# Attention with a mixture of experts behind it: probabilities divided by their row sums on VectorE, instead of attended rows multiplied by transposed norms

## The chip, the cores and the metric

The kernel runs on one core of a Trainium2 chip. The core has TensorE (matrix products into PSUM), VectorE, ScalarE and GpSimd (elementwise work; GpSimd doesn't touch PSUM here), SyncE (which issues most DMAs), and SBUF and PSUM as on-chip memories. Each engine works through its own list of instructions in order and waits on semaphores for the others. The metric is the time of one execution on the device, in microseconds; the median of three runs of the kernel before is 633.29 us (632.36 to 633.71).

## The reference, cut to what matters

Eight batches of 256 tokens of width 256. Layer norm, multi-head attention with 16 heads and a compressed key and value, residual, layer norm, a mixture of 8 experts with 2 taken per token and a shared expert, residual. The part that the change touches:

```
scores  = einsum('bthd,bshd->btsh', q, k) * SCALE       # 256 x 256 for each head
weights = softmax(scores, axis=2)                        # exp(scores - max) / sum
attn    = einsum('btsh,bshd->bthd', weights, v)          # attended rows
out     = attn.reshape(b, s, NH * DV) @ Wout
```

All of it is float32. The kernel multiplies Wkv_b into Wq and Wout beforehand, so that a head's value is the latent of 64 columns, and two heads make one tile of 128 attended rows.

## The kernel before, in words

Float32 products are made of three products of rounded halves: each operand is split into a high part (`_hi`, a copy that rounds) and a low part (`_lo`, the difference), and `three` (line 226) issues high x high, high x low and low x high.

The attention runs over 64 pairs of heads (`PAIRS`; eight pairs to a batch). Every engine has a loop over the pair number `g`, written out by hand, in which the steps of several pairs are interleaved, and side work of other batches (layer norms, routing, splitting of weights) is placed by `r = g % 8`. The order in these loops is the order on the engines; nothing is rescheduled.

The way of a head `h = 2g + n`: TensorE's `scores` fill a bank of PSUM; VectorE's `maxima` (L1434) takes the negated maximum of each row; ScalarE's `exps` (L1244) writes the exponentials to `probs` in SBUF and the sum of each row to `rsum`; TensorE's `turn` (L978) transposes `probs`; ScalarE's `probs_hi` and VectorE's `probs_lo` (L299) split the transposed tile out of its bank; TensorE's `attend` multiplies it with the latents. The two heads of a pair add into one half of the bank `ps_o`, `ps_o[:, 0, :]`.

The division by the row sums is done behind `attend`. VectorE's `inverse` (L1441) takes the reciprocals of a pair's sums, two heads at once, and `spread` (L1448) repeats each over 64 columns. TensorE's `norms` (L1004) transposes these two tiles into the other half of `ps_o`; ScalarE's `norm_out` copies them to SBUF; VectorE's `attended` (L1461) multiplies the attended rows in the bank by them into `on`. ScalarE's `attended_hi` and GpSimd's `attended_lo` (L1790) split `on`, and TensorE's `project` multiplies by Wout. `attend` of the next pair waits for the norm copy (`norm_done`), which itself waits for the multiply.

In one turn `g` of the loop VectorE's order is: `query_cos(g + 3)` (L1429), `attended(g - 2)`, `inverse(g)`, the maxima of head 2g + 2, `spread(g)`, both `probs_lo` of pair g - 1, the side work, the maxima of head 2g + 3. TensorE's: scores of head 2g + 2, turn of head 2g - 1, side work, `query(g + 4)`, `norms(g - 1)`, scores of head 2g + 3, `project(g - 3)`, turn of head 2g, attend of both heads of pair g - 1. `turn(2g)` waits for the exponentials of head 2g.

GpSimd's loop holds the rotation of the queries (`rotate`, two `tensor_tensor` of 128x512, L1779 and L1782; the second waits for `query_cos`), `query_lo` (L1786, 128x512, waits for ScalarE's `query_hi`), `attended_lo`, side work, and the scattering of routed rows by DMA (L1801).

Of the kernel before, what the change touches and what calls it, by code (L numbers as in the profile page):

```python
# [5 lines left out]
F32 = mybir.dt.float32  # L6
F32R = mybir.dt.float32r
I32 = mybir.dt.int32
ALU = mybir.AluOpType
ACT = mybir.ActivationFunctionType  # L10
AX = mybir.AxisListType

P = 128
B, S, D = 8, 256, 256
NT = S // P
KD = D // P
NH, DN, DR, DV, RANK = 16, 128, 64, 128, 64
# [3 lines left out]
PAIRS = B * NP  # L21
# [34 lines left out]
def tile(j):  # L56
    return slice(j * P, (j + 1) * P)


class Events:  # L60


    def __init__(self, nc, ctx):
        def sem(name):
# [8 lines left out]

        self.q_full, self.qraw_done, self.qcos_done, self.qrot_part, self.qrot_done, self.qhi_done, self.qlo_done = map(
            sem, ("q_full", "qraw_done", "qcos_done", "qrot_part", "qrot_done", "qhi_done", "qlo_done"))
        self.small_inv, self.rinv_done, self.norm_full, self.norm_done, self.on_done, self.ohi_done, self.olo_done, self.out_done = map(
            sem, ("small_inv", "rinv_done", "norm_full", "norm_done", "on_done", "ohi_done", "olo_done", "out_done"))

        self.s_full, self.max_done, self.exp_done = map(sem, ("s_full", "max_done", "exp_done"))
        self.t_full, self.phi_done, self.plo_done, self.pv_done = map(sem, ("t_full", "phi_done", "plo_done", "pv_done"))  # L80
# [669 lines left out]
def loop(nc, L, d):  # L750
    ev = L.events
    with ExitStack() as ctx:
# [32 lines left out]
        with ExitStack() as attending:  # L785
            def at(name, shape, dt=F32):
                return attending.enter_context(nc.sbuf_tensor(name, shape, dt))

            qswap = [at(f"qswap{n}", [P, 2, S]) for n in range(2)]
            qf = [at(f"qf{n}", [P, 2, S]) for n in range(2)]  # L790
            q_hi, q_lo = ([at(f"q_{x}{n}", [P, 2, S], F32R) for n in range(2)] for x in ("hi", "lo"))
            probs = [at(f"probs{n}", [P, NT, S]) for n in range(3)]
            with ExitStack() as early:
                F = Front(nc, L, lambda name, shape, dt=F32: early.enter_context(nc.sbuf_tensor(name, shape, dt)),
                          lambda name: ctx.enter_context(nc.semaphore(name)))
            pT_hi, pT_lo = ([at(f"pT_{x}{n}", [P, NT, S], F32R) for n in range(3)] for x in ("hi", "lo"))
            rinv_1 = [at(f"rinv_1{n}", [P, NT, 2]) for n in range(2)]
            rinv = [at(f"rinv{n}", [P, NT, 2, RANK]) for n in range(2)]
            norm = at("norm", [P, S])
            on = [at(f"on{n}", [P, S]) for n in range(2)]  # L800
            o_hi, o_lo = ([at(f"o_{x}{n}", [P, S], F32R) for n in range(2)] for x in ("hi", "lo"))


# [54 lines left out]
        def batch(b):  # L858
            return 0 <= b < B

        def pair(g):
            return 0 <= g < PAIRS
# [77 lines left out]
        def _(pe):  # L940
# [29 lines left out]
                last.then_inc(ev.s_full, 1)  # L970

            def turn(h):
                pe.wait_ge(ev.exp_done, h + 1)
                if h >= 2:
                    pe.wait_ge(ev.plo_done, h - 1)
                for c in range(NT):
                    for j in range(NT):
                        last = nc.tensor.transpose(turned[h % 2][:, c, tile(j)], probs[h % 3][:, j, tile(c)], L.ident[:, :])  # L978
                last.then_inc(ev.t_full, 1)

            def attend(h):
                g, n = divmod(h, 2)
                i = g // NP
                pe.wait_ge(ev.plo_done, h + 1)
                if n == 0:
                    pe.wait_ge(ev.norm_done, g + 1)
                if n == 0 and g % NP == 0:
                    pe.wait_ge(ev.kvlo_done, i + 1)
                hi, lo = L.kv_hi[i % 2], L.kv_lo[i % 2]
                wide = "p n c -> p (n c)"  # L990
                last = three(L.ps_o[:, 0, :],
                             [(hi[:, c, half[n], :].rearrange(wide), lo[:, c, half[n], :].rearrange(wide),
                               pT_hi[h % 3][:, c, :], pT_lo[h % 3][:, c, :]) for c in range(NT)], start=n == 0, stop=n == 1, skip=True)
                last.then_inc(ev.pv_done, 1)

            def norms(g):

                if g == 0:
                    pe.wait_ge(F.wlo_done, NH)
                pe.wait_ge(ev.rinv_done, g + 1)  # L1000
                if g >= 1:
                    pe.wait_ge(ev.on_done, g)
                for j in range(NT):
                    last = nc.tensor.transpose(L.ps_o[:, 1, tile(j)], rinv[g % 2][:, j, :, :].rearrange("p n c -> p (n c)"), L.ident[:, :])  # L1004
                last.then_inc(ev.norm_full, 1)

            def project(g):
                i, p = divmod(g, NP)
# [121 lines left out]
            for g in range(PAIRS):  # L1130
# [16 lines left out]
                    logits(i - 1)  # L1147
                if pair(g + 4):
                    query(g + 4)
                if pair(g - 1):  # L1150
                    norms(g - 1)
                if pair(g + 1):
                    scores(2 * (g + 1) + 1)
                if pair(g - 3):
# [5 lines left out]
            turn(HEADS - 1)  # L1160
            gate_up(0, 0)
            project(PAIRS - 3)
            norms(PAIRS - 1)
            attend(HEADS - 2)
            attend(HEADS - 1)
            project(PAIRS - 2)
# [41 lines left out]
            last = ES * B - 1  # L1208
# [11 lines left out]
        def _(act):  # L1220
            copy = lambda out, src: nc.scalar.activation(out, src, ACT.Copy)  # L1221
# [29 lines left out]
                    act.wait_ge(ev.pv_done, h - 2)  # L1251
                copy(pT_hi[h % 3][:, :, :], turned[h % 2][:, :, :]).then_inc(ev.phi_done, 1)

            def norm_out(g):
                act.wait_ge(ev.norm_full, g + 1)
                if g >= 1:
                    act.wait_ge(ev.on_done, g)
                copy(norm[:, :], L.ps_o[:, 1, :]).then_inc(ev.norm_done, 1)

            def attended_hi(g):  # L1260
                act.wait_ge(ev.on_done, g + 1)
                if g >= 2:
                    act.wait_ge(ev.out_done, g - 1)
                copy(o_hi[g % 2][:, :], on[g % 2][:, :]).then_inc(ev.ohi_done, 1)

            def normal_f(b):
                act.wait_ge(ev.rsf_done, b + 1)
# [80 lines left out]
            for g in range(PAIRS):  # L1348
# [7 lines left out]
                    attended_hi(g - 2)  # L1356
                if pair(g + 1):
                    exps(2 * (g + 1))
                if pair(g - 1):
                    norm_out(g - 1)  # L1360
                if r == 4 and batch(i - 1):
                    normal_f(i - 1)
                if r == 0 and i >= 1 and batch(i + 1):
# [13 lines left out]
                probs_hi(2 * g)  # L1377
            probs_hi(HEADS - 1)
            attended_hi(PAIRS - 2)
            norm_out(PAIRS - 1)  # L1380
            silu(0, 0)
            attended_hi(PAIRS - 1)
            unit_hi(0, 0)
# [35 lines left out]
        def _(dve):  # L1419
            vec = nc.vector  # L1420
# [15 lines left out]
            def inverse(g):  # L1436
                p = g % NP
                dve.wait_ge(ev.exp_done, 2 * g + 2)
                if g >= 2:
                    dve.wait_ge(ev.rinv_done, g - 1)  # L1440
                vec.reciprocal(rinv_1[g % 2][:, :, :], rsum[:, 2 * p:2 * p + 2, :].rearrange("p n j -> p j n")).then_inc(ev.small_inv, 1)  # L1441

            def spread(g):

                dve.wait_ge(ev.small_inv, g + 1)
                if g >= 2:
                    dve.wait_ge(ev.norm_full, g - 1)
                vec.tensor_reduce(rinv[g % 2][:, :, :, :].rearrange("p j n c -> p (j n) c"),  # L1448
                                  rinv_1[g % 2][:, :, :].rearrange("p j n -> p (j n)").unsqueeze(2).unsqueeze(3).to_broadcast([P, 2 * NT, RANK, 1]),
                                  AX.X, ALU.max).then_inc(ev.rinv_done, 1)  # L1450

            def probs_lo(h):
                dve.wait_ge(ev.phi_done, h + 1)
                minus_hi(pT_lo[h % 3][:, :, :], turned[h % 2][:, :, :], pT_hi[h % 3][:, :, :]).then_inc(ev.plo_done, 1)

            def attended(g):
                dve.wait_ge(ev.pv_done, 2 * g + 2)
                dve.wait_ge(ev.norm_done, g + 1)
                if g >= 2:
                    dve.wait_ge(ev.olo_done, g - 1)  # L1460
                vec.tensor_tensor(on[g % 2][:, :], L.ps_o[:, 0, :], norm[:, :], ALU.mult).then_inc(ev.on_done, 1)  # L1461

            def residual(b):
                dve.wait_ge(ev.out_done, NP * (b + 1))
# [189 lines left out]
            for g in range(PAIRS):  # L1654
                i, r = divmod(g, NP)
                if pair(g + 3):
                    query_cos(g + 3)
                if pair(g - 2):
                    attended(g - 2)
                inverse(g)  # L1660
                if pair(g + 1):
                    maxima(2 * (g + 1))
                spread(g)
                if pair(g - 1):
                    probs_lo(2 * (g - 1))
                    probs_lo(2 * (g - 1) + 1)
                if r == 2 and batch(i - 1):
                    residual(i - 1)
                if r == 3 and batch(i + 1):
# [24 lines left out]
                    places(i - 2)  # L1694
                if pair(g + 1):
                    maxima(2 * (g + 1) + 1)
            attended(PAIRS - 2)
            probs_lo(HEADS - 2)
            probs_lo(HEADS - 1)
            units(0, 0)  # L1700
            masks(B - 2)
            attended(PAIRS - 1)
            unit_lo(0, 0)
            units(0, 1)
            places(B - 2)
# [62 lines left out]
        def _(pool):  # L1768
            gp = nc.gpsimd
# [15 lines left out]
                pool.wait_ge(ev.qhi_done, g + 1)  # L1785
                gp.tensor_tensor(q_lo[g % 2][:, :, :], qf[g % 2][:, :, :], q_hi[g % 2][:, :, :].bitcast(F32), ALU.subtract).then_inc(ev.qlo_done, 1)  # L1786

            def attended_lo(g):
                pool.wait_ge(ev.ohi_done, g + 1)
                gp.tensor_tensor(o_lo[g % 2][:, :], on[g % 2][:, :], o_hi[g % 2][:, :].bitcast(F32), ALU.subtract).then_inc(ev.olo_done, 1)  # L1790

            def scatter(b, n):

                if n == 0:
# [36 lines left out]
            for g in range(PAIRS):  # L1831
# [8 lines left out]
                    prep_latents(i + 1)  # L1840
                if r == 7 and batch(i + 2):
                    power_a(i + 2)
                if pair(g - 3):
                    attended_lo(g - 3)
                if pair(g + 3):
                    rotate(g + 3)
                if pair(g + 2):
# [4 lines left out]
                    scatter(i - 2, light.index(r))  # L1852
                if r == 0 and batch(i - 3):
                    scatter(i - 3, 3)
            attended_lo(PAIRS - 3)
            attended_lo(PAIRS - 2)
            attended_lo(PAIRS - 1)
            power_f(B - 1)
            for b in (B - 2, B - 1):
                for n in range(TOP * NT):  # L1860
# [34 lines left out]
```

## Time and profile before

| what | us |
|---|---|
| median of 3 runs | 633.29 |
| the profiled execution | 640.3 |
| its span, first to last instruction | 638.6 |
| TensorE busy, matmuls (96% of the span) | 611.4 |
| VectorE busy (74%) | 469.9 |
| ScalarE busy (74%) | 474.8 |
| GpSimd busy (64%) | 410.1 |

The mean granted clock of TensorE was 0.974 of full speed. Busy time is the union of an engine's instructions; as matmuls overlap in the pipeline, a TensorE that is busy throughout needn't be at its peak. In the rows further down, PE is TensorE, PEld its loading of weights, DVE VectorE, ACT ScalarE, POOL GpSimd; L with a number is a line of the kernel. The sum of the page's shares says little by itself, since the front (weights are prepared, some 50 us) and the tail (the experts, from about 470 us on) are other programs than the attention between them.

### The profile page before, as it was taken

How to read it: one execution, taken by the hardware profiler on the slowest of the kernel's cores; microseconds unless marked ns; L12 is line 12 of the kernel's file. 1: busy time of each engine (PE TensorE's matmuls, PEld its weight loads, DVE VectorE, ACT ScalarE, POOL GpSimd, SP SyncE). 2: the span in 40 equal slices, each digit the busy share in tenths (PEclk: the TensorE clock that was granted, in tenths of full speed). 3: DMA queues.
4: the chain of work that ended last, by engine and by line, in shares of the span. 5: the costliest groups of instructions: out<-in, count | busy, mean ns of one | idle time of the engine just before them, and what ended most of it. 6: DMA issues, size and time to landing. Idle time of an engine off the chain costs nothing. (4 is left out here: it accounts for less than half of the span.)

```text
span 638.6 us, 15728 instructions
## 1 busy us (share of the span) xinstructions
PE 611.4 (96%) x4916; PEld 596.4 (93%) x4916; DVE 469.9 (74%) x1406; ACT 474.8 (74%) x1331; POOL 410.1 (64%) x455
## 2 busy tenths in 40 slices
PE   9988999999999999999999999999988889999995
PEld 8878999999999999899999999999978879999994
DVE  6666787877886888778688788778755666666486
ACT  4669899898998989779898898979854335565531
POOL 1466797786897889679789988978603204444500
PEclk9997999999999999999999999999989689999997
DMA  9891000000001001000100100011403055444292
GB/s 254 254 332 29 2 1 3 2 2 34 10 10 42 10 18 44 8 16 5 43 18 10 43 9 19 34 53 43 149 1 133 33 152 166 131 119 133 77 316 87
DMA packets 34024, 45.41 MB, mean 71 GB/s; under 512 B 4056, under 2 KB 29112, under 8 KB 33944
## 3 DMA queue, kind: packets, MB, share of 16 engines
q1 hardware_dynamic: 29160, 34.56, 17.2%
q0 software_dynamic: 3408, 9.34, 4.5%
q8 instruction: 42, 0.69, 0.5%
q10 hardware_dynamic: 1376, 0.50, 0.3%
q14 instruction: 38, 0.31, 0.2%
HBM read 27.57 MB, written 16.82 MB: 70 GB/s over the span
## 5 line engine op out<-in xcount | busy, mean ns | idle before, releaser
L1244 ACT ACTIVATE probs<-ps_s,nmax 128x256 f32<-128x256 f32 x256 | 118.9, 475 | 14.4 <-DVE nmax L1434 14.3
L1779 POOL TENSOR_TENSOR qswap<-qswap,qsin 128x512 f32<-128x512 f32 x64 | 83.2, 1300 | 45.6 <-ACT qswap L1221 45.6
L226 PE MATMUL ps_q<-xa,wq_hi 128*128 128x256 f32 x512 | 101.0, 295 | 4.3 <-DVE qf L1429 4.3
L1434 DVE TENSOR_REDUCE nmax<-ps_s 128x2 f32<-128x512 f32 x128 | 86.9, 679 | 11.1 <-PE ps_s L226 10.6
L1221 ACT ACTIVATE pT_hi<-ps_t 128x512 fp32r<-128x512 f32 x128 | 76.6, 598 | 19.6 <-PE ps_t L978 18.2
L1782 POOL TENSOR_TENSOR qf<-qf,qswap 128x512 f32<-128x512 f32 x64 | 82.7, 1293 | 12.9 <-DVE qf L1429 8.9
L1786 POOL TENSOR_TENSOR q_lo<-qf,q_hi 128x512 fp32r<-128x512 f32 x64 | 83.0, 1297 | 6.7 <-ACT q_hi L1221 6.6
L226 PEld LDWEIGHTS ps_q<-xa,wq_hi 128*128 128x128 f32 x512 | 79.9, 192 | 6.0 <-DVE qf L1429 4.0
L299 DVE TENSOR_TENSOR pT_lo<-ps_t,pT_hi 128x512 fp32r<-128x512 f32 x128 | 81.9, 681 | 0.0
L226 PE MATMUL ps_s<-kT_hi,q_hi 128*128 128x256 f32 x256 | 78.3, 306 | 2.1 <-ACT probs L1244 2.1
L978 PE MATMUL ps_t<-ident,probs 128*128 128x128 f32 x512 | 78.0, 275 | 1.3 <-DVE pT_lo L299 1.2
L226 PE MATMUL ps_o<-pT_hi,kv_hi 128*128 128x256 f32 x256 | 77.3, 302 | 0.8 <-ACT norm L1221 0.8
L1221 ACT ACTIVATE qswap<-ps_q 32x512 f32<-32x512 f32 x128 | 75.5, 590 | 2.3
L1807 POOL DMA_INDIRECT routed_out<-yb,to x39 | 37.4, 959 | 60.1 <-DVE to L1569 57.4
L226 PE MATMUL ps_q<-xa,wq_lo 128*128 128x256 f32 x256 | 73.0, 285 | 0.0
L226 PE MATMUL ps_s<-kT_hi,q_lo 128*128 128x256 f32 x256 | 72.5, 283 | 0.0
L226 PE MATMUL ps_s<-kT_lo,q_hi 128*128 128x256 f32 x256 | 72.3, 282 | 0.0
L226 PE MATMUL ps_o<-pT_hi,kv_lo 128*128 128x256 f32 x256 | 72.0, 281 | 0.0
L226 PE MATMUL ps_o<-pT_lo,kv_hi 128*128 128x256 f32 x256 | 71.9, 281 | 0.0
L978 PEld LDWEIGHTS ps_t<-ident,probs 128*128 128x128 f32 x512 | 60.3, 143 | 1.7 <-issue 1.7
L1790 POOL TENSOR_TENSOR o_lo<-on,o_hi 128x256 fp32r<-128x256 f32 x64 | 47.3, 739 | 20.1 <-ACT o_hi L1221 19.8
L1429 DVE TENSOR_TENSOR qf<-ps_q,qcos 128x512 f32<-128x512 f32 x64 | 43.8, 684 | 14.7 <-ACT qswap L1221 14.6
(337 smaller groups left out, 1924.1 us busy)
## 6 DMA issues: line engine op xcount, KB each, us to landing
xg<-routed_in SPq DMA_DIRECT2D x39, 129.0 KB
normal_turned<-xf SPq DMA_DIRECT2D x8, 512.0 KB, 2.8
wq_raw<-Wq_dram SPq DMA_DIRECT2D x16, 192.0 KB, 4.6
x<-x_dram SPq DMA_DIRECT2D x8, 256.0 KB, 4.9
xa<-normal_turned SPq DMA_DIRECT2D x4, 512.0 KB, 4.8
mgu_hi<-routed_out SPq DMA_DIRECT2D x4, 512.0 KB, 5.2
mgu_lo<-routed_out SPq DMA_DIRECT2D x4, 512.0 KB, 8.0
out_dram<-x SPq DMA_DIRECT2D x8, 256.0 KB, 2.9
```

The costliest lines, as they stand in the source:

```text
L226: last = nc.tensor.matmul(out, stat, mov, start=start and n == 0, stop=stop and n == len(terms) - 1, skip_group_check=skip)
L299: return vec.tensor_tensor(lo, src, hi.bitcast(F32), ALU.subtract)
L978: last = nc.tensor.transpose(turned[h % 2][:, c, tile(j)], probs[h % 3][:, j, tile(c)], L.ident[:, :])
L1221: copy = lambda out, src: nc.scalar.activation(out, src, ACT.Copy)
L1244: last = nc.scalar.activation(probs[h % 3][:, j, :], L.ps_s[h % 2][:, j, :], ACT.Exp, bias=nmax[:, h % NH, j:j + 1], accum_out=rsum[:, h % ...
L1429: vec.tensor_tensor(qf[g % 2][:, :, :], L.ps_q[:, :, :], L.qcos[:, :].unsqueeze(1).to_broadcast([P, 2, S]), ALU.mult).then_inc(ev.qcos_don ...
L1434: vec.tensor_reduce(nmax[:, h % NH, :], L.ps_s[h % 2][:, :, :], AX.X, ALU.max, negate=True).then_inc(ev.max_done, 1)
L1779: gp.tensor_tensor(qs, qs, L.qsin[:, :].unsqueeze(1).to_broadcast([P, 2, S]), ALU.mult).then_inc(ev.qrot_part, 1)
L1782: gp.tensor_tensor(to, to, qs, ALU.add).then_inc(ev.qrot_done, 1)
L1786: gp.tensor_tensor(q_lo[g % 2][:, :, :], qf[g % 2][:, :, :], q_hi[g % 2][:, :, :].bitcast(F32), ALU.subtract).then_inc(ev.qlo_done, 1)
L1790: gp.tensor_tensor(o_lo[g % 2][:, :], on[g % 2][:, :], o_hi[g % 2][:, :].bitcast(F32), ALU.subtract).then_inc(ev.olo_done, 1)
L1807: gp.indirect_dma_start(ys[:, :], bass.IndirectOffsetOnAxis(to[:, j:j + 1], 0), yb[j % 3][:, :], None).then_inc(ev.y_stored[j % 3], 16)
```

## The change

`spread`, `norms` and `norm_out` are gone, with the buffers `rinv`, `norm` and `on`. VectorE's new `scale(h)` multiplies the exponentials of a head, in place in `probs`, by the reciprocals of their row sums: two `tensor_scalar` of 128x256 for each head, four for a pair. `turn` waits for that instead of for the exponentials. `attended_hi` copies straight from the bank, and `attended_lo` is VectorE's: the bank less the high part. `attend` of the next pair waits for that subtraction instead of the norm copy.

```diff
@@ TensorE
             def turn(h):
-                pe.wait_ge(ev.exp_done, h + 1)
+                pe.wait_ge(ev.scaled, h + 1)
...
             def attend(h):
                 pe.wait_ge(ev.plo_done, h + 1)
-                if n == 0:
-                    pe.wait_ge(ev.norm_done, g + 1)
+                if h == 0:
+                    pe.wait_ge(F.wlo_done, NH)
+                if n == 0 and g >= 1:
+                    pe.wait_ge(ev.olo_done, g)
...
-            def norms(g):
...
-                for j in range(NT):
-                    last = nc.tensor.transpose(L.ps_o[:, 1, tile(j)], rinv[g % 2][:, j, :, :].rearrange("p n c -> p (n c)"), L.ident[:, :])
-                last.then_inc(ev.norm_full, 1)
@@ ScalarE
-            def norm_out(g):
...
             def attended_hi(g):
-                act.wait_ge(ev.on_done, g + 1)
+                act.wait_ge(ev.pv_done, 2 * g + 2)
                 if g >= 2:
                     act.wait_ge(ev.out_done, g - 1)
-                copy(o_hi[g % 2][:, :], on[g % 2][:, :]).then_inc(ev.ohi_done, 1)
+                copy(o_hi[g % 2][:, :], L.ps_o[:, 0, :]).then_inc(ev.ohi_done, 1)
@@ VectorE
-            def spread(g):
...
+            def scale(h):
+
+                g, n = divmod(h, 2)
                 dve.wait_ge(ev.small_inv, g + 1)
...
+                for j in range(NT):
+                    last = vec.tensor_scalar(probs[h % 3][:, j, :], probs[h % 3][:, j, :], rinv_1[g % 2][:, j, n:n + 1], None, ALU.mult)
+                last.then_inc(ev.scaled, 1)
...
-            def attended(g):
...
-                vec.tensor_tensor(on[g % 2][:, :], L.ps_o[:, 0, :], norm[:, :], ALU.mult).then_inc(ev.on_done, 1)
+            def attended_lo(g):
+                dve.wait_ge(ev.ohi_done, g + 1)
+                minus_hi(o_lo[g % 2][:, :], L.ps_o[:, 0, :], o_hi[g % 2][:, :]).then_inc(ev.olo_done, 1)
...
-                if pair(g - 2):
-                    attended(g - 2)
                 inverse(g)
                 if pair(g + 1):
                     maxima(2 * (g + 1))
-                spread(g)
+                scale(2 * g)
+                scale(2 * g + 1)
                 if pair(g - 1):
                     probs_lo(2 * (g - 1))
                     probs_lo(2 * (g - 1) + 1)
+                if pair(g - 2):
+                    attended_lo(g - 2)
@@ GpSimd
-            def attended_lo(g):
...
```

## Rows read from the trace of the kernel before

**Rows 1.** Busy time by stretch: us, then each engine's us (instructions), granted clock, DMA share, GB/s.
```profile
105.40:430.40 325.00, 321.21 (x2736) 319.37 (x2735) 256.93 (x735) 283.95 (x795) 270.45 (x283) 0.99 0.06 21
...
309.40:317.90 8.50, 8.16 (x71) 7.92 (x70) 4.85 (x10) 6.50 (x21) 5.44 (x6) 1.00 0.05 19
...
sum 53.80, PE 53.27 PEld 52.95 DVE 42.89 ACT 47.80 POOL 46.15; mean PE 6.66 PEld 6.62 DVE 5.36 ACT 5.97 POOL 5.77
```

**Rows 2.** Timeline of TensorE, one pair: start us, length us, engine, line, operation [idle before].
```profile
318.69 0.38 PE L1004 MATMUL ps_o<-ident,rinv 128*128 128x128 f32 x2
...
319.02 0.28 PE L226 MATMUL ps_s<-kT_lo,q_hi 128*128 128x256 f32 x1
319.14 0.28 PE L226 MATMUL ps_s<-kT_hi,q_lo 128*128 128x256 f32 x1
...
320.67 0.36 PE L226 MATMUL ps_o<-pT_hi,kv_hi 128*128 128x256 f32 x1
```

**Rows 3.** Timeline of VectorE, two pairs.
```profile
301.80 0.42 DVE L1461 TENSOR_TENSOR on<-ps_o,norm 128x256 f32<-128x256 f32 x1 [0.20 <-PE ps_o L226]
302.14 0.17 DVE L1441 RECIPROCAL rinv<-rsum 128x4 f32<-128x4 f32 x1
...
303.12 0.41 DVE L1448 TENSOR_REDUCE rinv<-rinv 128x256 f32<-128x256 f32 x1
...
316.42 0.69 DVE L1429 TENSOR_TENSOR qf<-ps_q,qcos 128x512 f32<-128x512 f32 x1 [1.29 <-ACT qswap L1221]
317.02 0.41 DVE L1461 TENSOR_TENSOR on<-ps_o,norm 128x256 f32<-128x256 f32 x1
317.95 0.18 DVE L1441 RECIPROCAL rinv<-rsum 128x4 f32<-128x4 f32 x1 [0.51 <-ACT probs L1244]
...
318.62 0.41 DVE L1448 TENSOR_REDUCE rinv<-rinv 128x256 f32<-128x256 f32 x1
318.94 1.28 DVE L299 TENSOR_TENSOR pT_lo<-ps_t,pT_hi 128x512 fp32r<-128x512 f32 x2
```

**Rows 4.** Timeline of ScalarE: a head's exponentials, from the first to the last instruction.
```profile
316.90 0.47 ACT L1244 ACTIVATE probs<-ps_s,nmax 128x256 f32<-128x256 f32 x1
...
317.70 0.21 ACT L1244 ACTIVATION_READ_ACCUMULATOR probs<-ps_s,nmax 128x1 f32 x1
```

**Rows 5.** Timeline of GpSimd in the same two pairs.
```profile
303.11 1.30 POOL L1786 TENSOR_TENSOR q_lo<-qf,q_hi 128x512 fp32r<-128x512 f32 x1
...
317.83 1.29 POOL L1782 TENSOR_TENSOR qf<-qf,qswap 128x512 f32<-128x512 f32 x1
319.08 1.29 POOL L1786 TENSOR_TENSOR q_lo<-qf,q_hi 128x512 fp32r<-128x512 f32 x1
```

**Rows 6.** Groups of VectorE by shape: busy us, mean ns | idle before.
```profile
L1549 DVE TENSOR_SCALAR taken<-taken,counts 128x39 f32<-128x39 f32 x1 | 0.2, 239 | 0.0
...
L666 DVE TENSOR_SCALAR turns<-theta 128x64 f32<-128x64 f32 x1 | 0.2, 196 | 0.0
...
L1548 DVE TENSOR_SCALAR first_f<-first_f 128x39 f32<-128x39 f32 x1 | 0.2, 184 | 0.0
```

**Rows 7.** Timelines: one VectorE instruction at two places, and GpSimd at the second.
```profile
157.35 0.18 DVE L1497 TENSOR_SCALAR choice<-rest 128x16 f32<-128x16 f32 x1
...
427.24 1.14 DVE L1497 TENSOR_SCALAR choice<-rest 128x16 f32<-128x16 f32 x1
...
427.06 1.29 POOL L1779 TENSOR_TENSOR qswap<-qswap,qsin 128x512 f32<-128x512 f32 x1
```

**Rows 8.** Timelines of VectorE and GpSimd in the front.
```profile
16.35 0.35 DVE L716 TENSOR_TENSOR wq_lo<-wq_raw,wq_hi 128x128 fp32r<-128x128 f32 x1 [1.06 <-POOL wq_hi L746]
...
16.50 0.36 POOL L746 CAST wq_hi<-wq_raw 128x128 fp32r<-128x128 f32 x1
...
16.62 0.38 DVE L716 TENSOR_TENSOR wq_lo<-wq_raw,wq_hi 128x128 fp32r<-128x128 f32 x1
```

**Rows 9.** A gap on TensorE (timeline), and a stretch behind it (columns of rows 1).
```profile
468.26 1.04 PE L978 MATMUL ps_t<-ident,probs 128*128 128x128 f32 x4 [1.24 <-DVE pT_lo L299]
...
468.30:471.70 3.40, 3.40 (x17) 3.40 (x18) 1.70 (x3) 1.22 (x3) 0.14 (x1) 0.50 0.00 0
```

More of the change, by code:

```diff
@@ L75, in __init__ @@
             sem, ("q_full", "qraw_done", "qcos_done", "qrot_part", "qrot_done", "qhi_done", "qlo_done"))
-        self.small_inv, self.rinv_done, self.norm_full, self.norm_done, self.on_done, self.ohi_done, self.olo_done, self.out_done = map(
-            sem, ("small_inv", "rinv_done", "norm_full", "norm_done", "on_done", "ohi_done", "olo_done", "out_done"))
+        self.small_inv, self.scaled, self.ohi_done, self.olo_done, self.out_done = map(
+            sem, ("small_inv", "scaled", "ohi_done", "olo_done", "out_done"))
         self.s_full, self.max_done, self.exp_done = map(sem, ("s_full", "max_done", "exp_done"))
@@ L797, in loop @@
             rinv_1 = [at(f"rinv_1{n}", [P, NT, 2]) for n in range(2)]
-            rinv = [at(f"rinv{n}", [P, NT, 2, RANK]) for n in range(2)]
-            norm = at("norm", [P, S])
-            on = [at(f"on{n}", [P, S]) for n in range(2)]
             o_hi, o_lo = ([at(f"o_{x}{n}", [P, S], F32R) for n in range(2)] for x in ("hi", "lo"))
@@ L994, in attend @@
                 last.then_inc(ev.pv_done, 1)
-            def norms(g):
[L998 to L1002, printed above, removed]
-                for j in range(NT):
-                    last = nc.tensor.transpose(L.ps_o[:, 1, tile(j)], rinv[g % 2][:, j, :, :].rearrange("p n c -> p (n c)"), L.ident[:, :])
-                last.then_inc(ev.norm_full, 1)
             def project(g):
@@ L1149, in _ @@
                     query(g + 4)
-                if pair(g - 1):
-                    norms(g - 1)
                 if pair(g + 1):
@@ L1162, in _ @@
             project(PAIRS - 3)
-            norms(PAIRS - 1)
             attend(HEADS - 2)
@@ L1252, in probs_hi @@
                 copy(pT_hi[h % 3][:, :, :], turned[h % 2][:, :, :]).then_inc(ev.phi_done, 1)
-            def norm_out(g):
[L1255 to L1258, printed above, removed]
             def attended_hi(g):
-                act.wait_ge(ev.on_done, g + 1)
+                act.wait_ge(ev.pv_done, 2 * g + 2)
                 if g >= 2:
                     act.wait_ge(ev.out_done, g - 1)
-                copy(o_hi[g % 2][:, :], on[g % 2][:, :]).then_inc(ev.ohi_done, 1)
+                copy(o_hi[g % 2][:, :], L.ps_o[:, 0, :]).then_inc(ev.ohi_done, 1)
             def normal_f(b):
@@ L1358, in _ @@
                     exps(2 * (g + 1))
-                if pair(g - 1):
-                    norm_out(g - 1)
                 if r == 4 and batch(i - 1):
@@ L1379, in _ @@
             attended_hi(PAIRS - 2)
-            norm_out(PAIRS - 1)
             silu(0, 0)
@@ L1439, in inverse @@
                 if g >= 2:
-                    dve.wait_ge(ev.rinv_done, g - 1)
+                    dve.wait_ge(ev.scaled, 2 * g - 2)
                 vec.reciprocal(rinv_1[g % 2][:, :, :], rsum[:, 2 * p:2 * p + 2, :].rearrange("p n j -> p j n")).then_inc(ev.small_inv, 1)
-            def spread(g):
+            def scale(h):
+                g, n = divmod(h, 2)
                 dve.wait_ge(ev.small_inv, g + 1)
[L1446 to L1450, printed above, removed]
+                for j in range(NT):
+                    last = vec.tensor_scalar(probs[h % 3][:, j, :], probs[h % 3][:, j, :], rinv_1[g % 2][:, j, n:n + 1], None, ALU.mult)
+                last.then_inc(ev.scaled, 1)
             def probs_lo(h):
@@ L1454, in probs_lo @@
                 minus_hi(pT_lo[h % 3][:, :, :], turned[h % 2][:, :, :], pT_hi[h % 3][:, :, :]).then_inc(ev.plo_done, 1)
-            def attended(g):
[L1457 to L1460, printed above, removed]
-                vec.tensor_tensor(on[g % 2][:, :], L.ps_o[:, 0, :], norm[:, :], ALU.mult).then_inc(ev.on_done, 1)
+            def attended_lo(g):
+                dve.wait_ge(ev.ohi_done, g + 1)
+                minus_hi(o_lo[g % 2][:, :], L.ps_o[:, 0, :], o_hi[g % 2][:, :]).then_inc(ev.olo_done, 1)
             def residual(b):
@@ L1696, in _ @@
                     maxima(2 * (g + 1) + 1)
-            attended(PAIRS - 2)
+            attended_lo(PAIRS - 2)
             probs_lo(HEADS - 2)
@@ L1701, in _ @@
             masks(B - 2)
-            attended(PAIRS - 1)
+            attended_lo(PAIRS - 1)
             unit_lo(0, 0)
@@ L1786, in query_lo @@
                 gp.tensor_tensor(q_lo[g % 2][:, :, :], qf[g % 2][:, :, :], q_hi[g % 2][:, :, :].bitcast(F32), ALU.subtract).then_inc(ev.qlo_done, 1)
-            def attended_lo(g):
-                pool.wait_ge(ev.ohi_done, g + 1)
-                gp.tensor_tensor(o_lo[g % 2][:, :], on[g % 2][:, :], o_hi[g % 2][:, :].bitcast(F32), ALU.subtract).then_inc(ev.olo_done, 1)
             def scatter(b, n):
@@ L1842, in _ @@
                     power_a(i + 2)
-                if pair(g - 3):
-                    attended_lo(g - 3)
                 if pair(g + 3):
@@ L1854, in _ @@
                     scatter(i - 3, 3)
-            attended_lo(PAIRS - 3)
-            attended_lo(PAIRS - 2)
-            attended_lo(PAIRS - 1)
             power_f(B - 1)
```

## The prediction

> **What bounds the kernel now.** I first cut the span into stretches. Between 105.4 and 430.4 us lie 48 pairs of heads, 6.77 us each, and TensorE is busy for 321.21 of these 325 us [rows 1]. Cut at VectorE's reciprocal, the eight pairs of one batch take 53.80 us, of which TensorE is busy 53.27 and VectorE 42.89: TensorE sets the period, and VectorE has 10.91 / 8 = 1.36 us free in a pair [rows 1]. The pairs differ: in one of 8.50 us VectorE is busy only 4.85 [rows 1], so in the shorter ones it has less than the mean left. What counts is VectorE's order inside a pair, and who makes it wait.
>
> Next I read one pair engine by engine [rows 2 to 5]. VectorE: query_cos (316.42), the multiply of the attended rows (317.02), the reciprocal (317.95, after an idle 0.51 for ScalarE's exponentials), maxima, spread (318.62), two probs_lo (from 318.94, 1.28 together). TensorE: the norm transposes at 318.69, attend at 320.67. GpSimd: its long tensor_tensor of 1.29 us nearly end to end, the last from 319.08 to 320.37.
>
> **The change part by part.** Per pair:
>
> *TensorE.* The two norm transposes go. They start at 318.69 and the second score matmul behind them at 319.02; matmuls of the same group follow each other every 0.12, so it would come at 318.81. That is 0.21 a pair [rows 2]; over 62 pairs (the first and the last run beside the front and the tail) 13 us. It is on the path, since TensorE bounds.
>
> *ScalarE.* The norm copy goes (one 128x256 activation) and attended_hi reads the bank instead of SBUF. I cost it at nothing: ScalarE is busy 283.95 of 325 us [rows 1] and loses work.
>
> *GpSimd.* It loses attended_lo, a 128x256 subtract, and may itself be held by a scaling now and then, four times 0.26 at most; it was not the bound (270.45 of 325 [rows 1]) and stays below. Cost: nothing. Without that room its late rotations would hold scores, a pair later.
>
> *VectorE, moved and removed.* Spread goes: from its start to its successor's 0.32. The multiply by the norms goes from the head of the pair and a subtraction of the same shape, with one PSUM operand, comes behind probs_lo: 0.34 against 0.34 (301.80 to 302.14 [rows 3]). But the multiply stood partly in time that VectorE spent waiting anyway: from the start of the exponentials to the reciprocal it is 316.90 to 317.95, 1.05 us [rows 3, 4], and query_cos covers 0.60 of it (316.42 to 317.02). If VectorE is late, exponentials and query_cos both start behind the last maxima, and 0.45 stays idle.
>
> *VectorE, added: four scalings of 128x256, SBUF to SBUF, with a scalar from memory.* The trace has none of that size. 25 columns more (39 to 64) cost 12 ns, and a scalar from memory 55 ns [rows 6]: 196 + 192 x 0.48 + 55 = 0.34 us, less about 0.08 by which VectorE's instructions overlap (spread: 0.41 long, 0.32 from start to start): 0.26. From below 0.20 (no cost for the scalar), from above 0.34, what the 128x256 multiply takes from start to start [rows 3]. I take 0.26: 1.04 for the four. The Trainium skill, VectorE: DVE Perf Modes, section "The TRN2 errata", would give an estimate of (58 + 128) / 0.96 = 194 ns each; by that the forecast falls by some 16 us.
>
> VectorE's work in a pair becomes 5.36 - 0.32 + 1.04 = 6.08, with the idle 0.45 6.53, against a period of 6.73 before. Without anything more that nearly fits.
>
> *VectorE, added: waiting for GpSimd.* Here the trace speaks against the change. A 128x16 tensor_scalar from SBUF to SBUF takes 0.18 us, but 1.14 when a GpSimd tensor_tensor starts 0.18 before it: it ends as that one ends, 428.35 [rows 7]. The four scalings are of this kind. What they replace (tensor_reduce, and a multiply with a PSUM operand) shows no such delay beside the same GpSimd work: spread takes 0.41 under query's second rotation [rows 3, 5]. In an unrelated place GpSimd gets in between two adjacent VectorE instructions: the cast that starts at 16.50, during the first, is through at 16.86, while the second, begun at 16.62, ends at 17.00 [rows 8]. So I read that whichever asks first goes first, and that a run of four can be split.
>
> The Trainium skill, SBUF — State Buffer, section "Who interferes with whom", says just this: one port pair of SBUF is shared by the two engines and is held for a whole instruction, and a tensor_scalar may need it. The trace agrees (1.14 against 0.18).
>
> Now place the scalings. The first would start where spread does, 318.62, inside the rotation's second half (317.83 to 319.12): it waits 0.50. By then q_lo's subtract has asked (319.08) and goes before the second scaling, which waits to 320.37, 1.25 more. The other two find GpSimd free [rows 5]. In the pair at 302 it is much the same: spread at 303.12, q_lo from 303.11 to 304.41, one wait of 1.29 [rows 3, 5]. It isn't chance: the second half of the rotation waits for query_cos, q_lo follows it at once, and reciprocal, maxima and scalings follow query_cos on VectorE. When VectorE falls behind, this phase holds. Bounds of the wait: 0 and 1.8 (0.50 + 1.29). I take 1.2, one q_lo less the 0.1 in which a blocked instruction has its start-up behind it.
>
> Queued behind the scalings are both probs_lo, the new subtraction, the side work (residual, masks, splits) and the second maxima. TensorE waits for them: attend needs probs_lo and now also the subtraction, since the bank that it writes is free only after that (it waited for the norm copy before). In the pair shown, probs_lo would end at about 322.0 and the subtraction at 322.3, where attend now starts at 320.67 [rows 2, 3].
>
> *Sum.* VectorE needs 6.53 + 1.2 = 7.73 in a mean pair; TensorE's 6.73 - 0.21 = 6.52 hides below it, so its saving is not seen. 7.73 - 6.73 = 1.0 a pair, 62 pairs: +62 us. (In the pair of 8.50 VectorE is busy only 4.85 and does not bound, which adds a little to the mean of the maxima; GpSimd's o_lo, which now and then delayed the small VectorE instructions, goes, which takes a little.) The profiled execution took 640.3 us (span 638.6), so 702; the median of the runs is 7.0 lower: 695 us.
>
> **Rivals.**
> 1. *The waits are short.* VectorE keeps its turn through the four scalings, with 0.3 of waiting for the first, or they run at the multiply's rate without needing anything that GpSimd holds (4 x 0.34, also 0.3 more). Then a pair needs 6.53 + 0.3 = 6.83, 1.47 above today's 5.36, and the pairs with little TensorE work get longer, the long ones don't: the batch of rows 1 becomes 42.89 + 8 x 1.47 + 2.0 = 56.6 (the 2.0 because the pair of 8.50 stays at 8.3, where VectorE has 4.85 + 1.47). That is +0.35 a pair, +22 us: 655. For it: no scaling of 256 columns was seen waiting. Against it: the 1.14 and the cast that got in between [rows 7, 8].
> 2. *Faster: TensorE's 0.21 comes through whole.* VectorE has 1.36 us free; it decides as long as what VectorE gets, 0.72 of work and 0.45 of idle time, stays below 1.36 - 0.21, so only with no wait for GpSimd at all: -13 us, 620. For it: TensorE is busy 53.27 of 53.80. Against it: the overlap with q_lo in both pairs read.
> 3. *The clock falls too.* TensorE now idles once a pair, about 1.2 us ahead of attend. After such a gap (1.24 us, ending 468.26) the granted clock was 0.50 from 468.3 to 471.7 [rows 9]. If a third of the pairs lost 1.7 us so, +35: 730. Against it: where TensorE waits, lost clock comes partly out of the waiting.
>
> **How the numbers follow.** Forecast 0.60 (its own range 670 to 726: a wait of 0.8 to 1.7), rival 1 0.20, rival 2 0.13, rival 3 0.07. A measurement of this kernel tells 0.2%, 1.3 us, from no change. Faster 0.13, same 0.03 (between rivals 1 and 2), slower 0.84. The range from 640 to 728 leaves out rival 2 and the upper part of rival 3.
>
> **What would show it.** Right: scalings with a mean well over 0.34 us, many of about 1.3 us that end as q_lo ends; VectorE busy near 7.3 of each 7.7 us; TensorE idle ahead of attend, released by VectorE's subtraction; pairs of about 7.7 us. Rival 1: scalings of 0.3 to 0.4 and q_lo starting late instead. Rival 2: pairs of 6.5 and TensorE as full as now. Rival 3: a granted clock below 0.95 within the pairs. The forecast is wrong if the scalings meet GpSimd and don't wait, or wait and attend still comes on time.

## The result and the profile after

The changed kernel takes 718.34 us (median of 4 runs, 717.19 to 721.3), the kernel before beside it 633.5: a ratio of 1.1315, 95% interval 1.1269 to 1.1361, or 85 us slower. The profiled execution took 717.2 us with a span of 715.4.

First the 48 pairs that answer to the stretch of [rows 1] (columns as there), from the kernel after:

```profile
113.20:502.80 389.60, 339.56 (x2649) 320.86 (x2648) 348.44 (x879) 267.88 (x747) 239.74 (x235) 0.97 0.05 18
```

A pair takes 389.60 / 48 = 8.12 us instead of 6.77. VectorE is now the fuller engine, 348.44 / 48 = 7.26 us of a pair against 5.35 before; TensorE, busy 98.8% of the stretch before, has 87%.

Next the group of the scalings on the page (busy us, mean ns of one | idle before):

```profile
L1424 DVE TENSOR_SCALAR probs<-probs,rinv 128x256 f32<-128x256 f32 x256 | 153.7, 660 | 0.0
```

The shortest of them takes 0.339 us, so 0.32 of the mean 0.66 is something else. One pair of VectorE's timeline and GpSimd's in the same pair show what:

```profile
333.17 0.18 DVE L1417 RECIPROCAL rinv<-rsum 128x4 f32<-128x4 f32 x1 [0.49 <-ACT probs L1229]
333.26 0.66 DVE L1410 TENSOR_REDUCE nmax<-ps_s 128x2 f32<-128x512 f32 x1
333.84 1.48 DVE L1424 TENSOR_SCALAR probs<-probs,rinv 128x256 f32<-128x256 f32 x1
335.24 1.36 DVE L1424 TENSOR_SCALAR probs<-probs,rinv 128x256 f32<-128x256 f32 x1
336.52 0.34 DVE L1424 TENSOR_SCALAR probs<-probs,rinv 128x256 f32<-128x256 f32 x1
336.78 0.34 DVE L1424 TENSOR_SCALAR probs<-probs,rinv 128x256 f32<-128x256 f32 x1
337.04 1.28 DVE L299 TENSOR_TENSOR pT_lo<-ps_t,pT_hi 128x512 fp32r<-128x512 f32 x2
338.24 0.41 DVE L299 TENSOR_TENSOR o_lo<-ps_o,o_hi 128x256 fp32r<-128x256 f32 x1
```

```profile
332.48 1.31 POOL L1752 TENSOR_TENSOR qswap<-qswap,qsin 128x512 f32<-128x512 f32 x1
333.87 1.29 POOL L1755 TENSOR_TENSOR qf<-qf,qswap 128x512 f32<-128x512 f32 x1
335.12 1.32 POOL L1759 TENSOR_TENSOR q_lo<-qf,q_hi 128x512 fp32r<-128x512 f32 x1
```

The first scaling ends at 335.31, 0.15 after the rotation's second step (335.16); the second at 336.60, 0.16 after q_lo (336.44). The third and fourth, with GpSimd idle, take 0.34. In [rows 3] the stretch from the spread to the first probs_lo is 0.32 us; here it is 3.20.

This pair is one of the worst: in 11 of the 64 the four scalings wait for more than 1.8 us together, in the median pair for 1.16. A common pair has one long wait, of the second scaling:

```profile
318.37 0.41 DVE L1424 TENSOR_SCALAR probs<-probs,rinv 128x256 f32<-128x256 f32 x1
318.70 1.38 DVE L1424 TENSOR_SCALAR probs<-probs,rinv 128x256 f32<-128x256 f32 x1
317.35 1.28 POOL L1755 TENSOR_TENSOR qf<-qf,qswap 128x512 f32<-128x512 f32 x1 [2.00 <-DVE qf L1405]
318.59 1.34 POOL L1759 TENSOR_TENSOR q_lo<-qf,q_hi 128x512 fp32r<-128x512 f32 x1
```

The first ends 0.15 behind the rotation's second step, with little lost; q_lo has begun meanwhile, and the second ends 0.15 behind it. Of the 256 scalings 89 take over 0.5 us; 86 of these end 0.15 us behind the rotation's second step (24) or behind q_lo (62), and in 48 of the 64 pairs it is the second scaling that waits for q_lo.

Then TensorE's timeline behind the first of these pairs, and who waited for whom in the 48 pairs (us in total, times, longest), TensorE first and then VectorE:

```profile
335.63 0.28 PE L226 MATMUL ps_y<-wo_hi,o_lo 128*128 128x256 f32 x1
337.87 0.63 PE L975 MATMUL ps_t<-ident,probs 128*128 128x128 f32 x4 [1.95 <-DVE pT_lo L299]
338.80 0.36 PE L226 MATMUL ps_o<-pT_hi,kv_hi 128*128 128x256 f32 x1 [0.30 <-DVE o_lo L299]
```

```profile
PE ps_t L975 <- DVE pT_lo L299: 31.9, 27, 2.0
PE ps_o L226 <- DVE o_lo L299: 9.6, 32, 0.3
```

```profile
DVE rinv L1417 <- ACT probs L1229: 26.1, 49, 0.8
DVE qf L1405 <- ACT qswap L1206: 7.8, 6, 1.3
DVE nmax L1410 <- PE ps_s L226: 4.5, 7, 0.9
```

TensorE is released first by probs_lo, at the turn of the next head, which needs the bank that probs_lo reads, and only then by the subtraction, at attend.

### The profile page after: what moved, and what is told of

The parts are those of the page before. It is cut to its first block and busy times, and to the rows that moved or that the text cites. A ratio compares the mean times of both kernels' runs of the same rounds, so it can differ in the third digit from the quotient of the medians.

```text
span 715.4 us, 15283 instructions
## 1 busy us (share of the span) xinstructions
PE 628.7 (88%) x4788; PEld 592.4 (83%) x4788; DVE 587.2 (82%) x1598; ACT 454.5 (64%) x1267; POOL 368.2 (51%) x391
## 5 line engine op out<-in xcount | busy, mean ns | idle before, releaser
L1424 DVE TENSOR_SCALAR probs<-probs,rinv 128x256 f32<-128x256 f32 x256 | 153.7, 660 | 0.0
L975 PE MATMUL ps_t<-ident,probs 128*128 128x128 f32 x512 | 81.3, 283 | 46.7 <-DVE pT_lo L299 46.4
L226 PE MATMUL ps_o<-pT_hi,kv_hi 128*128 128x256 f32 x256 | 79.4, 310 | 14.7 <-DVE o_lo L299 12.8
L1759 POOL TENSOR_TENSOR q_lo<-qf,q_hi 128x512 fp32r<-128x512 f32 x64 | 85.1, 1329 | 8.3 <-ACT q_hi L1206 8.2
L226 PE MATMUL ps_s<-kT_hi,q_hi 128*128 128x256 f32 x256 | 75.2, 294 | 2.2 <-ACT probs L1229 2.1
L226 PE MATMUL ps_o<-pT_hi,kv_lo 128*128 128x256 f32 x256 | 74.8, 292 | 0.0
L226 PE MATMUL ps_s<-kT_hi,q_lo 128*128 128x256 f32 x256 | 74.5, 291 | 0.0
L226 PE MATMUL ps_o<-pT_lo,kv_hi 128*128 128x256 f32 x256 | 74.5, 291 | 0.0
L226 PE MATMUL ps_s<-kT_lo,q_hi 128*128 128x256 f32 x256 | 74.3, 290 | 0.0
L226 PEld LDWEIGHTS ps_o<-pT_hi,kv_hi 128*128 128x128 f32 x256 | 50.6, 198 | 27.0 <-DVE pT_lo L299 25.1
```

Source lines behind the costliest of these rows:

```text
L226: last = nc.tensor.matmul(out, stat, mov, start=start and n == 0, stop=stop and n == len(terms) - 1, skip_group_check=skip)
L1424: last = vec.tensor_scalar(probs[h % 3][:, j, :], probs[h % 3][:, j, :], rinv_1[g % 2][:, j, n:n + 1], None, ALU.mult)
```

## Experiments

The theory was that VectorE sets the pace because its scalings wait for GpSimd. The rivals: VectorE simply has too much work or too long a chain with ScalarE; or any place in the pair would meet GpSimd; or TensorE is still on the path.

**gp_tiny and gp_tiny_before: take the suspected partner away.** GpSimd's three long instructions cut to 2 columns (the low parts of the query are set to zero once), in the changed kernel and, as control, in the kernel before:

```diff
-gp.tensor_tensor(to, to, qs, ALU.add)
+gp.tensor_tensor(to[:, :, 0:1], to[:, :, 0:1], qs[:, :, 0:1], ALU.add)
...
-gp.tensor_tensor(q_lo[g % 2][:, :, :], qf[g % 2][:, :, :], ...
+gp.tensor_tensor(q_lo[g % 2][:, :, 0:1], qf[g % 2][:, :, 0:1], ...
```

> The changed kernel, with GpSimd's three long instructions of a pair (both steps of the rotation, the low part of the query) cut to 2 columns each; the rest of the rotation and of the low part is left out. Theory (the scalings wait for GpSimd, 1.28 us a pair): all four scalings take 0.34, VectorE's busy time falls from 7.26 to about 6.0 a pair, and the time falls by 64 x 1.28 = 82 us to 636 (625 to 650). Rival (VectorE has too much work of its own, or its chain with ScalarE sets the pace; a wait that goes is replaced by the next one): the time stays above 690.

> Control: the kernel before, with the same three GpSimd instructions cut to 2 columns. Theory: GpSimd is not on the path there and nothing of weight waits for it, so 633 within 5 us. Rival (GpSimd's own length is on the path of the scores): it falls by 10 us or more, and gp_tiny has to be read against this run.

Measured: 633.16 us, ratio to the kernel before 0.9942 (0.9908 to 0.9976), and for the control 631.66, 0.9938 (0.9905 to 0.997). The stretch of the 48 pairs in gp_tiny:

```profile
104.40:425.40 321.00, 314.52 (x2640) 308.04 (x2638) 281.57 (x878) 267.48 (x747) 80.51 (x234) 1.00 0.06 21
```

and its group of the scalings on VectorE:

```profile
L1424 DVE TENSOR_SCALAR probs<-probs,rinv 128x256 f32<-128x256 f32 x256 | 76.9, 364 | 0.0
```

The scalings are back at 0.36, a pair at 6.69, and the two kernels differ by 1.5 us. So the whole loss needs GpSimd's long instructions beside the scalings; the control says that their length costs the kernel before some 4 us (2 to 6 by the interval).

**scale_2cols: is it the scalings' work or their wait?** `probs[h % 3][:, j, 0:2]` in place of `probs[h % 3][:, j, :]`; the other columns stay undivided.

> The changed kernel with the four scalings cut to 2 of their 256 columns (the other probabilities stay undivided). Theory (the wait does not depend on the size): the first two of a pair still take 0.5 to 1.3 us, only the work goes, 4 x 0.14 = 0.55 a pair, so 718 - 35 = 683 (668 to 698). Rival (the work of the scalings is the cost): waits vanish with the work, time below 645.

Measured: 693.71 us, 1.0924 (1.0871 to 1.0977). Its group of the scalings:

```profile
L1424 DVE TENSOR_SCALAR probs<-probs,rinv 128x2 f32<-128x2 f32 x256 | 127.0, 561 | 0.0
```

A scaling of 2 columns still takes 0.56 us in the mean (0.215 at the shortest). With 1/128 of the work, some 60 of the 85 us remain: it is mainly the wait.

**scale_late: is it the place in the pair?**

```diff
-                scale(2 * g)
-                scale(2 * g + 1)
                 if pair(g - 1):
                     probs_lo(2 * (g - 1))
                     probs_lo(2 * (g - 1) + 1)
                 if pair(g - 2):
                     attended_lo(g - 2)
+                scale(2 * g)
+                scale(2 * g + 1)
```

> The changed kernel with one thing moved: VectorE issues the four scalings behind both probs_lo and the subtraction instead of ahead of them, some 1.6 us later in the pair. Theory (the wait comes from the phase: reciprocal, maxima and scalings run just while GpSimd does its second rotation step and q_lo): the scalings then find GpSimd idle in most pairs, the wait falls from 1.28 to 0.3 or less a pair, time 718 - 64 x 1.0 = 655 (640 to 675). Rival (GpSimd is met wherever the scalings stand, it is busy 5 of 8.1 us a pair): wait still 1.0 or more, time above 700.

Measured: 667.45 us, 1.0517 (1.0462 to 1.0572). The stretch:

```profile
107.50:457.10 349.60, 323.46 (x2640) 308.25 (x2639) 312.02 (x879) 267.30 (x747) 239.25 (x235) 1.00 0.05 20
```

and its group of the scalings on VectorE:

```profile
L1424 DVE TENSOR_SCALAR probs<-probs,rinv 128x256 f32<-128x256 f32 x256 | 102.0, 460 | 0.0
```

Moving two lines gives back 51 us: the wait falls from 1.28 to 4 x (0.460 - 0.335) = 0.50 a pair. I had expected 0.3 or less. By the GpSimd instruction that ends just ahead of each, 0.24 of the 0.50 is still q_lo (met in 19 pairs), 0.12 the next rotation's first step and 0.08 the scattering DMAs; but the greater part was the phase, the place in the turn at which the scalings stand. The pair is still VectorE's: busy 6.50 of 7.28 us, idle 0.78, as it is idle 0.82 in gp_tiny and 0.86 in the changed kernel. The idle time stays and the pair follows VectorE's busy time.

**scale_accum: is it the form of the instruction?**

```diff
-vec.tensor_scalar(probs[...], probs[...], rinv_1[...], None, ALU.mult)
+vec.tensor_scalar(probs[...], probs[...], rinv_1[...], 0.0, ALU.mult, ALU.add, accum_out=scrap[:, h, j:j + 1])
```

> The changed kernel, with each scaling also writing out the sum of its row (an accumulator output into a scrap tile that nobody reads); same operands, same order, result unchanged. Theory (the scalings wait because of what this form of instruction takes of SBUF, as the Trainium skill, SBUF - State Buffer, section Who interferes with whom, has it: not the form that also writes out its accumulator): no scaling waits for GpSimd any more, each takes 0.40 to 0.60 instead, VectorE's own work grows by 0.6 to 1.0 a pair and 1.28 of waiting goes, so 675 to 705. Rival (any VectorE instruction that reads and writes SBUF waits for GpSimd): waits of 1 us and more stay, time 735 or above.

Measured: 671.49 us, 1.0591 (1.0551 to 1.063), a little better than I expected. One pair, VectorE's timeline (the accumulator reads between them left out) and GpSimd's:

```profile
336.17 0.47 DVE L1425 TENSOR_SCALAR_CACHE_REDUCE probs<-probs,rinv 128x256 f32<-128x256 f32 x1
...
336.56 0.47 DVE L1425 TENSOR_SCALAR_CACHE_REDUCE probs<-probs,rinv 128x256 f32<-128x256 f32 x1
...
337.37 0.47 DVE L1425 TENSOR_SCALAR_CACHE_REDUCE probs<-probs,rinv 128x256 f32<-128x256 f32 x1
```

```profile
335.39 1.30 POOL L1756 TENSOR_TENSOR qf<-qf,qswap 128x512 f32<-128x512 f32 x1
336.64 1.29 POOL L1760 TENSOR_TENSOR q_lo<-qf,q_hi 128x512 fp32r<-128x512 f32 x1
```

The same tiles, at the same place in the order, beside the same GpSimd work: no scaling is longer than 0.5 us, and none disturbs q_lo. Each is slower by itself (0.47 against 0.34), and still 47 us come back. So neither VectorE's nearness in time to GpSimd nor its use of SBUF as such makes it wait; it is this form of the instruction that does. What the form takes there no trace shows.

The Trainium skill, SBUF — State Buffer, section "Who interferes with whom", has the form with an accumulator output as the exception among the tensor_scalar; the trace agrees (0 of 256 above 0.5 us, against 89 of 256 in the changed kernel).

**scale_none: what is the rest of the change worth?** A memset of one column stands for each head's two scalings.

> The changed kernel without the scalings: a memset of one column stands for each head's two, so the division is left out and all else stays. Theory (TensorE bounds as soon as VectorE has room): TensorE's 0.21 a pair comes through, 633 - 13 = 620 (615 to 627). Rival (the idle time at the reciprocal, 0.52 a pair, and the new wait of attend keep VectorE on the path): 630 or above.

Measured: 615.52 us, 0.9693 (0.9667 to 0.9719). The stretch:

```profile
102.50:409.60 307.10, 307.10 (x2639) 306.81 (x2638) 239.90 (x782) 266.09 (x747) 235.75 (x235) 1.00 0.06 22
```

TensorE is busy for the whole stretch, 6.40 us a pair, and sets the pace. That is the kernel's limit with this scheme if the division cost nothing: 19 us below the kernel before, 103 below the changed one.

**pe_extra: is TensorE's saving seen in the changed kernel?** Two transposes of the identity ahead of the second head's scores, in the bank that those scores overwrite.

> The changed kernel with two 128x128 transposes put back on TensorE in every pair (into the scores' bank ahead of the second head's scores, which overwrite it; nobody reads them). Theory (VectorE sets the pace, so TensorE's saving was never seen): 718, within 4 us. Rival (TensorE is on the path in the changed kernel too): 731.

Measured: 719.56 us, 1.1335 (1.1304 to 1.1367), against 1.1315 (1.1269 to 1.1361) without them: no difference. The stretch:

```profile
113.40:502.80 389.40, 342.22 (x2745) 324.89 (x2744) 348.16 (x878) 267.89 (x747) 239.95 (x235) 0.99 0.05 18
```

TensorE's work put back into every pair costs nothing: the gain of the removed transposes is all hidden behind VectorE.

**half_act, half_act_swap, quarter_act_swap and act_gp: is there a version that beats both?** The scalings moved to engines that VectorE needn't share with. half_act has ScalarE scale the first head, behind attended_hi, and VectorE the second, late; in half_act_swap VectorE also takes the maxima ahead of the reciprocal; in quarter_act_swap ScalarE scales only one tile of four; in act_gp GpSimd takes the second head instead of VectorE.

```diff
+            def scale_a(h):
+                g, n = divmod(h, 2)
+                act.wait_ge(ev.small_inv, g + 1)
+                for j in range(NT):
+                    last = nc.scalar.activation(probs[h % 3][:, j, :], probs[h % 3][:, j, :], ACT.Copy, scale=rinv_1[g % 2][:, j, n:n + 1])
+                last.then_inc(ev.scaled_a, 1)
...
                     attended_hi(g - 2)
+                scale_a(2 * g)
```

> ScalarE scales the first head of a pair (two activations with a scale from SBUF, behind attended_hi), VectorE the second, behind probs_lo and the subtraction. Theory (ScalarE never waits for GpSimd, and VectorE's remaining two come when GpSimd is mostly idle): VectorE's busy time 7.26 - 1.28 - 0.52 + 0.2 = 5.7, ScalarE's 5.58 + 0.9 = 6.5, TensorE's 6.5: pairs of 6.8, time 635 (622 to 652). Rival (ScalarE, now the fullest engine, sets the pace through its order): 665 or above.

> half_act with one more move: VectorE takes the maxima of head 2g + 2 ahead of the reciprocal, in the 0.65 us a pair in which it otherwise waits for ScalarE's exponentials. Theory (that idle time is on the path): up to 0.3 of it comes off a pair of 6.74, time 625 (617 to 633), faster than the kernel before. Rival (ScalarE, busy 6.31 of 6.74, sets the pace): 638 within 4.

> As half_act_swap, but ScalarE scales only one of a pair's four tiles and VectorE three, late in the pair. If ScalarE sets the pace in half_act: below it, 625 to 632. If VectorE does, with one scaling more (0.26 and its share of waits): 638 to 650.

> As half_act, but GpSimd scales the second head of a pair, behind its low part of the query; VectorE scales nothing, so none of the scalings can wait for GpSimd. Theory (what held half_act was VectorE, with its two late scalings and the idle time ahead of them): VectorE's busy time falls to 5.0, ScalarE has 6.31, GpSimd 4.95 + 2 x 0.5 = 6.0, pairs of 6.5, time 622 (614 to 631), faster than the kernel before. Rival (ScalarE's order, busy 6.31 with what it must wait for, holds it): 638 within 5.

Measured: half_act 638.71 us, 1.0052 (1.0037 to 1.0068); half_act_swap 638.78, 1.0057 (1.0036 to 1.0079); quarter_act_swap 640.87, 1.0079 (1.0048 to 1.011); act_gp 656.28, 1.0326 (1.0289 to 1.0363). None beats the kernel before. half_act came out in its range; half_act_swap missed its theory and met its rival; quarter_act_swap met the case in which VectorE sets the pace; act_gp missed both its theory and its rival. half_act in its stretch, and TensorE's one wait there:

```profile
107.40:431.10 323.70, 309.73 (x2633) 306.79 (x2633) 272.02 (x782) 302.90 (x843) 237.68 (x235) 1.00 0.06 21
```

```profile
PE ps_q L226 <- DVE qf L1413: 13.9, 15, 1.5
```

It is 80 us faster than the changed kernel and within 4 us of the kernel before, with TensorE, VectorE and ScalarE at 6.45, 5.67 and 6.31 of 6.74 us. In half_act_swap VectorE's idle time ahead of the reciprocal went from 32.0 us in the stretch to 3.1, and the time didn't move. But the test isn't clean: VectorE's two scalings now met GpSimd more often (0.555 us in the mean against 0.465), and its busy time rose by 0.26 a pair. quarter_act_swap takes work from ScalarE and gets no faster either. What the trace of half_act does show is that TensorE has no other wait of weight than the one above, and that its 13.9 us are most of the 16.6 by which the stretch is longer than that of scale_none. In 4 of the 15 waits query_cos itself had waited 1.29 us for ScalarE; in the other 11 VectorE, without a pause ahead of it, came to query_cos late. So TensorE is held at two or three places in a batch, by VectorE's own queue (8.2 us) more than by ScalarE (5.7); no run removes these waits. act_gp failed for a plain reason: GpSimd needs 0.95 us for a scaling, where I had taken 0.5, and became the bound (322.86 of 335.30 us). The stretch:

```profile
106.00:441.30 335.30, 316.69 (x2627) 310.48 (x2625) 248.15 (x687) 303.76 (x843) 322.86 (x330) 0.98 0.06 20
```

and its group of the scalings on GpSimd:

```profile
L1772 POOL TENSOR_SCALAR probs<-probs,rinv 128x256 f32<-128x256 f32 x128 | 120.5, 951 | 7.9 <-DVE rinv L1426 7.9
```

## Why the prediction came out as it did

The direction and the mechanism were right, and the size too small: 62 us forecast, 85 measured, a time inside the range. Step by step:

- *The scaling itself*, 0.26 from start to start: measured the same (336.52 to 336.78). The estimate of 0.194 from the Trainium skill, VectorE: DVE Perf Modes, section "The TRN2 errata", was too low.
- *VectorE's own work*, 6.08 a pair: 7.26 busy less 1.28 of waiting is 5.98. Right.
- *The wait for GpSimd*, 1.2 a pair: 4 x (0.660 - 0.339) = 1.28. The chosen 1.2, one q_lo less the 0.1 of a start-up, is what the median pair shows (1.16), with the second scaling behind q_lo as foretold. The first scaling's wait for the rotation's second step, 0.50 in my placing, is over 0.5 us in only 7 pairs, and in the worst of them both waits come whole: 2.16 us in the first pair shown, above my bound of 1.8. gp_tiny, scale_2cols, scale_late and scale_accum each show it from another side.
- *The idle time*, 0.45 a pair: this is the term of the sum that was mis-sized. Measured 0.86: 26.1 / 48 = 0.54 ahead of the reciprocal, which the sum had, and 0.16 and 0.09 ahead of query_cos and the maxima, which it didn't. The waits of query_cos are 6, one in a batch. I had seen that the pairs with much side work, whose pace VectorE doesn't set, add to the mean, and had left it without a number. 0.41 more idle, 0.08 more wait and 0.10 less work make the 8.12 out of 7.73.
- *From the pair to the time.* The 48 pairs grew by 389.60 - 325.00 = 64.6 us where I had 48, the rest of the span by 12.2 where I had 14. In the profiled executions that is 76.8 against 62, a miss of 15. The other 8 of the 23 us by which the median missed come from the last step: I took 7.0 off because the profiled execution of before was slower than each of its timed runs; that of after was not.
- *TensorE's 0.21*: scale_none gives 6.40 against 6.77, 0.37 a pair; of it TensorE's busy time fell by (321.21 - 307.10) / 48 = 0.29. By the timed runs it is 19 us, 0.31 over 62 pairs, as the profiled execution of before took longer than its timed runs. I had read the cost of two transposes at one place; where the rest comes from wasn't tested. In the changed kernel none of it is seen (pe_extra), as forecast.
- *Who waits*: I named attend, held by the subtraction. In the trace it is mainly the turn of the next pair's head, ahead of attend, held by probs_lo through its bank (31.9 us against 9.6). The wait for the scalings' end is the same, so the sum doesn't change.

Rival 1, short waits, is out: 89 of 256 scalings took over 0.5 us. Rival 2, faster, is out too. It needed VectorE to get less than 1.36 - 0.21 = 1.15 us more, and by its own numbers it gets 0.72 + 0.45 = 1.17 even with no wait for GpSimd. gp_tiny, nearly without waits, bears this out: it is no faster than its control. Rival 3, the clock: the granted clock over the stretch was 0.97 against 0.99 [rows 1], and 0.99 in pe_extra with the same time, so it did not set the pace.

## What to carry to other kernels

Before an elementwise step moves to VectorE, look in the trace for small VectorE instructions of the same form that take several times their usual time: what another engine ends just ahead of their end is what they waited for, and here that wait didn't shrink with the tile. Where both engines' steps hang on the same event, they meet turn after turn, here in nearly every pair; two lines moved in the order, or another form of the same instruction, were worth some 50 of 85 us here. And a saving on the bounding engine counts only as long as the engine that pays for it stays below the bound, with its idle time and its waits counted too.

## What the runs showed of the hardware that I had not expected

- The start in the trace isn't the moment at which the two engines compete. The first scaling shown began 0.03 us ahead of GpSimd's instruction (333.84 and 333.87) and still waited for all of it. In the next pair one began 0.11 ahead of it (342.03 and 342.14), took 0.34, and GpSimd's took 1.39 in place of 1.29; the next two scalings then waited for one GpSimd instruction each:

```profile
342.03 0.34 DVE L1424 TENSOR_SCALAR probs<-probs,rinv 128x256 f32<-128x256 f32 x1
342.29 1.39 DVE L1424 TENSOR_SCALAR probs<-probs,rinv 128x256 f32<-128x256 f32 x1
343.61 1.38 DVE L1424 TENSOR_SCALAR probs<-probs,rinv 128x256 f32<-128x256 f32 x1
```

```profile
342.14 1.39 POOL L1755 TENSOR_TENSOR qf<-qf,qswap 128x512 f32<-128x512 f32 x1
343.50 1.34 POOL L1759 TENSOR_TENSOR q_lo<-qf,q_hi 128x512 fp32r<-128x512 f32 x1
```

- The contest is one-sided in its cost: VectorE loses up to 1.1 us each time, GpSimd about 0.1 (1.39 for 1.29 above). GpSimd's instructions are four times as long (1.3 against 0.34), which fits; other lengths were not tried.
- On GpSimd a tensor_scalar of 128x256 takes 0.95 us, more than the 0.74 of a subtraction of two such tiles in the kernel before.
